# Both heads' probability transposes ahead of the next score products in an attention loop

## The chip, the cores and the metric

The kernel runs on one core of a Trainium2 chip. The metric is the device time of one execution in microseconds (us), as the median of several. A core has a matrix engine (TensorE, PE in the profile; its weight loads are PEld), a vector engine (VectorE, DVE), a scalar engine (ScalarE, ACT) and GpSimd (POOL), and a queue that starts transfers (SyncE, SP). Each engine works through its own instructions in the order in which they are written, and waits on semaphores for the others. TensorE runs at one of two clocks, 1.2 GHz (shown as 0.50) or 2.4 GHz (shown as 1.00).

## What is computed

Two layers on 1024 tokens of width 256 (4 batches of 256). Each layer adds an attention-like step and a mixture of experts. The change lies in the second layer's attention, with 8 heads of 32 rows for each batch; queries come from the normalised residual `x`, keys and values from the context:

```python
def _L1_xattn_ref(q, k, v, gamma):
    qh = q.reshape(B, h, dq, Lq)
    kh = k.reshape(B, h, dq, Lk)
    vh = v.reshape(B, h, dv, Lk)
    qk = jnp.einsum('bhdq,bhdl->bhql', qh, kh) * scale
    sm = jax.nn.softmax(qk, axis=-1)
    ret = jnp.einsum('bhql,bhdl->bhdq', sm, vh)
    return gamma * ret.reshape(B, Dv, Lq)

x = x + _L0_xattn_ref(_layernorm(x), ctx)
x = x + _L0_ffn_ref(_layernorm(x), ...)
x = x + _L1_xattn_ref(_layernorm(x), ctx, ctx, gamma)
x = x + _L1_ffn_ref(_layernorm(x), ...)
```

## The kernel before

The tokens are held as 8 tiles of 128 rows (`x_sb`). One program runs the four steps one after the other: the first attention, the first mixture of experts (`tiles(L0)`), the second attention, the second mixture of experts (`tiles(L1)`). Nothing reorders the work: each engine's order is the order of the code in its block, and only semaphores tie the engines together.

The second attention has 32 heads, four to a tile of `x_sb`. TensorE has four kinds of work for them.

- `scores(p)` (L1377) makes the scores of the two heads 2p and 2p+1 into two of the banks 0 to 3. Before it overwrites a bank it waits on `p_raw` until the exponentials of the heads two steps back, up to 2p-3, have read theirs.
- `turn_p(g)` (L1389) transposes the exponentials of head g, four transposes of 128x128, into bank 4 (even head) or 5 (odd head). It waits on `p_raw` for the exponentials of head g, and on `pT_ready` until ScalarE has copied head g-2 out of the same bank.
- `values(t)` (L1400, L1408) spreads the reciprocal sums of tile t and multiplies the transposed exponentials with the values, into bank 6 or 7. It waits on `inv_ready` for the reciprocals and on `pT_ready` for the copies of the tile's four heads.
- `turn_rows` and the router's products (L1172, L1217) of the second mixture of experts follow the last heads.

ScalarE does, in this order for each head g: copy head g's transposed exponentials out of its bank (L676), then the exponentials of head g+3 (L668); at three places two normalisations of later queries stand in between (L549). Exponentials of head g wait for VectorE's negated maximum (`att_nm`, L1002).

VectorE takes the maximum of each head once its scores are there (four heads ahead). After the third head of a tile it writes out the tile before (L1013, L1015, L1017, which wait for that tile's values), after the fourth it takes the reciprocals (L1009). In between it combines rows of the first mixture of experts (L971, the early tiles only) and takes statistics (L731) or normalises finished tiles (L739). GpSimd computes reciprocal deviations beside it.

The TensorE loop is the last in the code below: for p from 0 to 15 it has the transposes of head 2p, the scores of step p+2 (while there are some), the transposes of head 2p+1, and at every second p the values of the tile before.

Of the kernel before, what the change touches and what calls it, by code (L numbers as in the profile page):

```python
# [48 lines left out]

def mk_xattn_ffn(nc, x, ctx, ctxT, router_w0, router_b0, w_gu0, w_dn0, gamma, router_w1, w_gu1, w_dn1, out):  # L50
    NT, _, H = x.shape
    C = H // P
    n_tok = NT * P
# [11 lines left out]
    with ExitStack() as es:  # L65
# [129 lines left out]

        at = 0
        _, at = part(at, (L1.S + L1.E) * L1.stride)
        vT, at = part(at, NB * C * H)
        vT = vT.rearrange("p (b k n) -> p b k n", b=NB, k=C)
# [240 lines left out]
        def _(pool):  # L440
# [84 lines left out]
            def deviations(i):  # L525
                _, tiles, asked, _ = chains[i]
                a, b = tiles[0], tiles[-1] + 1
                pool.wait_ge(stats_ready, i + 2)
                inverse_deviation(nc.gpsimd, link, tiles, SCALE if asked else 1.0)
                link(nc.gpsimd.tensor_tensor(nmr[:, a:b], mv[:, a:b, 0], rstd[:, a:b], ALU.mult))  # L530
                nc.gpsimd.tensor_scalar(nmr[:, a:b], nmr[:, a:b], -1.0, None, ALU.mult).then_inc(rstd_ready, 1)
# [567 lines left out]
        def _(pe):  # L1099
# [268 lines left out]
            def scores(p):  # L1368
                t = p // 2
                pe.wait_ge(kv_in[t // 2], 32)  # L1370
                pe.wait_ge(q_ready, t + 1)
                if p >= 2:
                    pe.wait_ge(p_raw, 4 * (p - 1))
                for q in range(2):
                    for g in (2 * p, 2 * p + 1):
                        rows = slice(g % HPT * HEAD, (g % HPT + 1) * HEAD)
                        ins = T.matmul(bank[g % 4][:, q * H:(q + 1) * H], xn[rows, t, q * P:(q + 1) * P], k_sb[rows, t, :],  # L1377
                                       start=True, stop=True, tile_position=(g % HPT * HEAD, 0))
                        if q == 1:
                            ins.then_inc(s_done, 1)  # L1380

            def turn_p(g):

                pe.wait_ge(p_raw, 2 * g + 2)
                if g >= 2:
                    pe.wait_ge(pT_ready, g - 1)
                for k in range(2):
                    for q in range(2):
                        ins = T.transpose(bank[4 + g % 2][:, (2 * k + q) * P:(2 * k + q + 1) * P],  # L1389
                                          pr_sb[:, g % 4, q, k * P:(k + 1) * P], ident[:])  # L1390
                ins.then_inc(tp_done, 1)

            def values(t):

                pe.wait_ge(inv_ready, t + 1)
                if t >= 2:
                    pe.wait_ge(att_ready, t - 1)
                for q in range(2):
                    for h in range(HPT):
                        T.matmul(bank[6 + t % 2][h * HEAD:(h + 1) * HEAD, H + q * P:H + (q + 1) * P],  # L1400
                                 inv_sb[:, t % 2, q, h:h + 1].broadcast_to([P, HEAD]), ident[:], start=True, stop=True,
                                 tile_position=(0, h * HEAD))
                pe.wait_ge(pT_ready, HPT * (t + 1))
                for k in range(2):
                    for h in range(HPT):
                        rows = slice(h * HEAD, (h + 1) * HEAD)
                        at = (t % 2) * P + h * HEAD
                        ins = T.matmul(bank[6 + t % 2][rows, 0:H], vT[:, t // 2, k, at:at + HEAD], pT_sb[:, (HPT * t + h) % (2 * HPT), k, :],  # L1408
                                 start=(k == 0), stop=(k == 1), tile_position=(0, h * HEAD))
                ins.then_inc(av_done, 1)  # L1410
# [2 lines left out]
            scores(1)  # L1413
            for p in range(nheads // 2):
                turn_p(2 * p)
                if p + 2 < nheads // 2:
                    scores(p + 2)
                turn_p(2 * p + 1)
                if p >= 2 and p % 2 == 0:
                    values(p // 2 - 1)  # L1420
            pe.wait_ge(p_raw, 2 * (nheads - 2))
# [65 lines left out]
```

## Time and profile before

| | us |
|---|---|
| median of 3 runs | 434.37 (434.23 to 435.19) |
| profiled execution, its own time | 434.23 |
| its span, first to last instruction | 432.5 |
| TensorE busy | 347.3 (80%) |
| VectorE busy | 264.0 (61%) |
| ScalarE busy | 195.2 (45%) |
| GpSimd busy | 166.2 (38%) |

The attention of the second layer lies between 248 and some 321 us of the span. Stretches are given in us from the span's start. The share of busy time is an average over stages with different limits, so the stage has to be read by itself. A row of a timeline has the start, the time to the end of the last instruction merged into it, engine, line, operation, and in square brackets the engine's idle time before it and what ended it. The clock is the granted TensorE clock, 1.00 or 0.50, or a value between where a stretch holds both.

### The profile page before, as it was taken

How to read it: one execution, taken by the hardware profiler on the slowest of the kernel's cores; microseconds unless marked ns; L12 is line 12 of the kernel's file. 1: busy time of each engine (PE TensorE's matmuls, PEld its weight loads, DVE VectorE, ACT ScalarE, POOL GpSimd, SP SyncE). 2: the span in 40 equal slices, each digit the busy share in tenths (PEclk: the TensorE clock that was granted, in tenths of full speed). 3: DMA queues.
4: the chain of work that ended last, by engine and by line, in shares of the span. 5: the costliest groups of instructions: out<-in, count | busy, mean ns of one | idle time of the engine just before them, and what ended most of it. 6: DMA issues, size and time to landing. Idle time of an engine off the chain costs nothing.

```text
span 432.5 us, 8046 instructions
## 1 busy us (share of the span) xinstructions
PE 347.3 (80%) x2303; PEld 194.0 (45%) x2303; DVE 264.0 (61%) x733; ACT 195.2 (45%) x453; POOL 166.2 (38%) x274
## 2 busy tenths in 40 slices
PE   0003398789999999999999169698885799999897
PEld 0001184434545554545455146465563344444354
DVE  3998948635555555555545877657578645555274
ACT  1341244355555555555542157678942255454010
POOL 2000301377666666666632023221130366773100
PEclk9999999999999999999999655769987799999999
DMA  7999995077232233234543888100002122331341
GB/s 244 371 239 306 258 257 151 1 234 207 91 100 86 87 97 99 86 88 110 169 164 120 338 256 219 31 0 2 2 2 98 36 83 90 100 97 50 114 167 49
DMA packets 28295, 57.30 MB, mean 132 GB/s; under 512 B 3806, under 2 KB 12734, under 8 KB 28254
## 3 DMA queue, kind: packets, MB, share of 16 engines
q1 hardware_dynamic: 20110, 37.85, 29.9%
q0 software_dynamic: 6528, 17.83, 13.5%
q10 hardware_dynamic: 1616, 1.11, 0.8%
q8 instruction: 21, 0.34, 0.4%
q14 instruction: 20, 0.16, 0.1%
HBM read 44.72 MB, written 12.06 MB: 131 GB/s over the span
## 4 chain that ended last, share of the span: by engine, by line
PE 67%; DVE 18%; issue 6%; DMA 4%; POOL 3%; ACT 1%; DVEq 0%; SPq 0%; POOLq 0%
PE bank L1299 21%; PE bank L1328 13%; PE bank L1310 5%; PE bank L1178 5%; PE bank L1377 4%; PE bank L1290 4%; PE bank L1389 3%; DMA xg<-m_xn,tab 2%; DVE x_sb L971 2%; PE bank L1217 2%; DVE st L731 2%; PE bank L1191 2%; PE bank L1408 2%; DMA x_sb<-x 2%; DVE att_nm L1002 1%
## 5 line engine op out<-in xcount | busy, mean ns | idle before, releaser
L1299 PE MATMUL bank<-arena,xT 128*64 x272 | 111.2, 491 | 1.1 <-ACT xT L630 1.1
L1302 PE MATMUL bank<-xn,xT 128*64 128x384 f32 (+1 forms) x272 | 111.2, 491 | 0.0
L515 POOL DMA_INDIRECT xg<-m_xn,tab x68 | 66.0, 971 | 62.5 <-PE bank L1290 30.6
L504 POOL DMA_INDIRECT m_ys<-ysb,dest x68 | 67.1, 986 | 38.8 <-DVE ysb L943 22.0
L1328 PE MATMUL bank<-arena,hT 96*64 (+1 forms) x272 | 70.5, 381 | 1.7 <-DVE hT L929 1.5
L1331 PE MATMUL bank<-xn,hT 96*64 96x256 f32 (+1 forms) x272 | 70.6, 381 | 0.0
L623 ACT ACTIVATE xn<-arena 128x768 f32 (+1 forms) x68 | 56.3, 828 | 22.0 <-issue 21.9
L955 DVE TENSOR_TENSOR hh<-sg,bank 128x192 f32<-128x192 f32 (+1 forms) x71 | 24.8, 349 | 60.4 <-ACT sg L646 60.4
L1328 PEld LDWEIGHTS bank<-arena,hT 96*64 96x64 f32 (+1 forms) x272 | 34.7, 135 | 39.1 <-issue 28.7
L630 ACT ACTIVATE xT<-bank 128x256 f32<-128x256 f32 x71 | 27.2, 384 | 48.1 <-PE bank L1290 47.9
L923 DVE COPY xn<-arena 96x512 f32 (+1 forms) x68 | 29.3, 431 | 23.8 <-issue 23.8
L1299 PEld LDWEIGHTS bank<-arena,xT 128*64 128x64 f32 x272 | 31.4, 136 | 23.0 <-issue 13.8
L318 POOL TENSOR_SCALAR ve<-mv 128x2 f32<-128x2 f32 (+1 forms) x7 | 1.3, 192 | 100.5 <-DVE mv L734 100.5
L646 ACT ACTIVATE sg<-bank 128x192 f32<-128x192 f32 (+1 forms) x71 | 23.2, 327 | 32.1 <-PE bank L1302 29.5
L943 DVE COPY ysb<-bank 128x256 f32<-128x256 f32 x68 | 28.9, 424 | 14.2 <-PE bank L1331 10.0
L668 ACT ACTIVATE arena<-bank,att_nm 128x256 f32<-128x256 f32 x64 | 29.8, 479 | 11.5 <-DVE att_nm L1002 11.5
L1331 PEld LDWEIGHTS bank<-xn,hT 96*64 96x64 f32 (+1 forms) x272 | 34.7, 135 | 0.0
L1002 DVE TENSOR_REDUCE att_nm<-bank 128x2 f32<-128x512 f32 x32 | 20.8, 674 | 19.7 <-PE bank L1377 19.5
L1302 PEld LDWEIGHTS bank<-xn,xT 128*64 128x64 f32 x272 | 31.4, 136 | 0.0
L1310 PEld LDWEIGHTS bank<-ident,hh 128*96 128x96 f32 (+1 forms) x142 | 12.3, 125 | 40.7 <-issue 37.9
L1310 PE MATMUL bank<-ident,hh 128*96 128x128 f32 (+1 forms) x142 | 29.8, 292 | 0.5 <-DVE hh L955 0.5
L929 DVE COPY hT<-bank 96x256 f32<-96x256 f32 (+1 forms) x71 | 29.3, 413 | 1.1 <-PE bank L1310 1.1
(179 smaller groups left out, 551.2 us busy)
## 6 DMA issues: line engine op xcount, KB each, us to landing
arena<-w_gu SPq DMA_DIRECT2D x3, 3456.0 KB, 29.7
arena<-w_dn SPq DMA_DIRECT2D x3, 1728.0 KB, 33.6
arena<-m_ys SPq DMA_DIRECT2D x8, 512.0 KB, 5.6
arena<-w_gu SPq DMA_DIRECT2D x2, 1408.0 KB
m_xn<-xn SPq DMA_DIRECT2D x2, 1024.0 KB, 11.0
arena<-m_ys SPq DMA_DIRECT2D x8, 256.0 KB, 3.7
arena<-w_dn SPq DMA_DIRECT2D x2, 704.0 KB
arena<-w_gu SPq DMA_DIRECT2D x1, 1152.0 KB, 11.6
```

What stands on the lines that cost most here:

```text
L504: nc.gpsimd.indirect_dma_start(out=ys_d[L.name], out_offset=bass.IndirectOffsetOnAxis(ap=dest[:, s:s + 1], axis=0), in_=ysb[:, s % BUFS, : ...
L515: nc.gpsimd.indirect_dma_start(out=xg[:, b, :], out_offset=None, in_=xn_d[L.name], in_offset=bass.IndirectOffsetOnAxis(ap=d["tab"][:, s:s ...
L623: nc.scalar.activation(second[L.name][0][:, s % 2, :], arena[:, bass.ds(off, L.gu)], ACT.Copy).then_inc(m["gu_second"], 1)
L668: nc.scalar.activation(pr_sb[:, g % 4, q, :], bank[g % 4][:, q * H:(q + 1) * H], ACT.Exp, bias=nm[:, g % 4, q:q + 1], accum_out=sum_sb[:, ...
L923: V.tensor_copy(second[L.name][1], arena[0:L.J, bass.ds(off + L.gu, 2 * H)]).then_inc(m["dn_second"], 1)
L929: V.tensor_copy(hT[0:L.J, s % 2].rearrange("p a m -> p (a m)"), bank[4 + s % 2][0:L.J, 0:2 * P]).then_inc(m["hT_copied"], 1)
L943: V.tensor_copy(ysb[:, s % BUFS, :], bank[6 + s % 2][:, 0:H]).then_inc(m["y_copied"], 1)
L1299: T.matmul(bank[2 + s % 2][0:BLOCK, 0:2 * J2], xT[:, s % 2, c, 0:BLOCK], arena[:, bass.ds(off + c * 2 * J2, 2 * J2)], start=(c == 0), stop ...
L1302: return T.matmul(bank[2 + s % 2][BLOCK:P, 0:2 * J2], xT[:, s % 2, c, BLOCK:P], gu2[:, s % 2, cols], start=(c == 0), stop=(c == C - 1), ti ...
L1310: ins = T.transpose(bank[4 + s % 2][0:L.J, a * P:(a + 1) * P], hh[:, s % 2, a * L.J:(a + 1) * L.J], ident[:])
L1328: T.matmul(bank[6 + s % 2][0:BLOCK, 0:H], hT[0:L.J, s % 2, a, 0:BLOCK], arena[0:L.J, bass.ds(off + L.gu + a * H, H)], start=(a == 0), stop ...
L1331: ins = T.matmul(bank[6 + s % 2][BLOCK:P, 0:H], hT[0:L.J, s % 2, a, BLOCK:P], dn2[:, a * H:(a + 1) * H], start=(a == 0), stop=(a == 1), ti ...
```

## The change

In the TensorE loop, the transposes of the odd head stand directly behind those of the even head, ahead of the scores of step p+2.

```diff
             for p in range(nheads // 2):
                 turn_p(2 * p)
+                turn_p(2 * p + 1)
                 if p + 2 < nheads // 2:
                     scores(p + 2)
-                turn_p(2 * p + 1)
                 if p >= 2 and p % 2 == 0:
                     values(p // 2 - 1)
```

Nothing else changes: the other engines' instructions and their order are the same, and so are all waits.

TensorE's order from the values of one tile (L1400, L1408) to those of the next, before; L1389 are transposes, four to a head, L1377 the scores of two heads:

```order
L1400 MATMUL bank<-ident,arena 32x128 x8
L1408 MATMUL bank<-arena 32x256 x8
L1389 MATMUL bank<-ident,arena 128x128 x4
L1377 MATMUL bank<-arena,xn 128x256 x4
L1389 MATMUL bank<-ident,arena 128x128 x8
L1377 MATMUL bank<-arena,xn 128x256 x4
L1389 MATMUL bank<-ident,arena 128x128 x4
```

The same place in the changed kernel:

```order
L1400 MATMUL bank<-ident,arena 32x128 x8
L1408 MATMUL bank<-arena 32x256 x8
L1389 MATMUL bank<-ident,arena 128x128 x8
L1377 MATMUL bank<-arena,xn 128x256 x4
L1389 MATMUL bank<-ident,arena 128x128 x8
L1377 MATMUL bank<-arena,xn 128x256 x4
```

Between the values and the first scores now stand eight transposes instead of four, and between the second scores and the next values none instead of four.

TensorE's order ahead of the first values (tile 0), with the waits, before; bank4 holds head 4, bank5 head 5, banks 0 and 1 the scores of heads 8 and 9, one half of the queries after the other:

```order
L1389 MATMUL bank4<-ident,arena 128x128 [waits pT_ready,p_raw]
L1389 MATMUL bank4<-ident,arena 128x128 x3
L1377 MATMUL bank0<-arena,xn 128x256 [waits p_raw,q_ready,kv_in1]
L1377 MATMUL bank1<-arena,xn 128x256
L1377 MATMUL bank0<-arena,xn 128x256
L1377 MATMUL bank1<-arena,xn 128x256
L1389 MATMUL bank5<-ident,arena 128x128 [waits pT_ready,p_raw]
L1389 MATMUL bank5<-ident,arena 128x128 x3
L1400 MATMUL bank6<-ident,arena 32x128 [waits inv_ready]
```

The same place in the changed kernel:

```order
L1389 MATMUL bank4<-ident,arena 128x128 [waits pT_ready,p_raw]
L1389 MATMUL bank4<-ident,arena 128x128 x3
L1389 MATMUL bank5<-ident,arena 128x128 [waits pT_ready,p_raw]
L1389 MATMUL bank5<-ident,arena 128x128 x3
L1377 MATMUL bank0<-arena,xn 128x256 [waits p_raw,q_ready,kv_in1]
L1377 MATMUL bank1<-arena,xn 128x256
L1377 MATMUL bank0<-arena,xn 128x256
L1377 MATMUL bank1<-arena,xn 128x256
L1400 MATMUL bank6<-ident,arena 32x128 [waits inv_ready]
```

Head 5's transposes, with their wait on `pT_ready`, have moved from behind the scores of heads 8 and 9 to ahead of them.

## Rows read from the trace of the kernel before

**Rows 1.** Page, 40 equal slices: granted TensorE clock, in tenths of full speed.

```profile
PEclk9999999999999999999999655769987799999999
```

**Rows 2.** Stretches by tile: busy time per engine (count), clock, DMA share, GB/s.

```profile
276.33:287.05 10.72, 10.72 (x64) 6.72 (x65) 5.66 (x14) 6.96 (x25) 3.91 (x21) 0.50 0.01 2
...
301.66:308.38 6.72, 5.83 (x64) 3.92 (x65) 4.53 (x11) 5.81 (x21) 2.71 (x14) 1.00 0.01 2
```

**Rows 3.** Chain that ended last, one tile: start, us, what.

```profile
301.66 0.64 PE bank L1400 x16
...
303.76 1.11 PE bank L1377 x8
304.87 0.67 DVE att_nm L1002
...
307.53 0.68 DVE att_nm L1002
```

**Rows 4.** Timeline of TensorE at the high clock: start, us, line, operation, idle before.

```profile
301.66 0.64 PE L1400 MATMUL bank<-ident,arena 128*32 128x128 f32 x16 [1.16 <-DVE arena L1009]
...
304.75 1.09 PE L1389 MATMUL bank<-ident,arena 128*128 128x128 f32 x8
305.77 1.13 PE L1377 MATMUL bank<-arena,xn 32*128 32x256 f32 x8
...
308.38 0.64 PE L1400 MATMUL bank<-ident,arena 128*32 128x128 f32 x16 [0.89 <-DVE arena L1009]
...
315.37 0.65 PE L1400 MATMUL bank<-ident,arena 128*32 128x128 f32 x16 [1.85 <-DVE arena L1009]
```

**Rows 5.** Timeline of TensorE in the first tiles, same columns.

```profile
254.12 1.11 PE L1389 MATMUL bank<-ident,arena 128*128 128x128 f32 x4 [3.81 <-ACT arena L668]
...
261.07 1.97 PE L1389 MATMUL bank<-ident,arena 128*128 128x128 f32 x8
262.97 2.08 PE L1377 MATMUL bank<-arena,xn 32*128 32x256 f32 x8
...
266.02 1.08 PE L1400 MATMUL bank<-ident,arena 128*32 128x128 f32 x16
...
276.33 1.08 PE L1400 MATMUL bank<-ident,arena 128*32 128x128 f32 x16 [3.30 <-DVE arena L1009]
```

**Rows 6.** Timelines of VectorE, then of ScalarE, in the first tiles.

```profile
259.95 0.69 DVE L1002 TENSOR_REDUCE att_nm<-bank 128x2 f32<-128x512 f32 x1
...
270.44 0.69 DVE L1002 TENSOR_REDUCE att_nm<-bank 128x2 f32<-128x512 f32 x1 [2.12 <-PE bank L1377]
...
261.58 1.08 ACT L549 ACTIVATE xn<-x_sb,nmr,rstd 128x256 f32<-128x256 f32 x2
262.57 0.58 ACT L676 ACTIVATE arena<-bank 128x512 f32<-128x512 f32 x1
```

**Rows 7.** Stretches by clock, columns as in rows 2.

```profile
248.00:268.40 20.40, 16.48 (x96) 11.00 (x96) 17.01 (x38) 14.26 (x46) 6.78 (x30) 0.50 0.84 239
268.50:273.00 4.50, 4.50 (x36) 3.06 (x32) 2.42 (x6) 3.53 (x12) 0.37 (x2) 1.00 0.57 129
...
276.30:288.90 12.60, 12.57 (x92) 8.04 (x96) 6.03 (x14) 8.84 (x30) 5.30 (x27) 0.50 0.01 2
289.00:316.20 27.20, 22.07 (x248) 14.85 (x244) 17.43 (x42) 22.15 (x78) 4.87 (x25) 1.00 0.01 2
316.30:319.60 3.30, 3.30 (x23) 2.49 (x16) 1.64 (x4) 1.34 (x3) 2.08 (x11) 0.50 0.00 0
```

**Rows 8.** Timeline of VectorE in the tile of 276.33.

```profile
282.20 0.69 DVE L1002 TENSOR_REDUCE att_nm<-bank 128x2 f32<-128x512 f32 x1 [4.77 <-PE bank L1377]
...
285.76 0.19 DVE L1009 RECIPROCAL arena<-arena 128x8 f32<-128x8 f32 x1
```

**Rows 9.** Behind the attention: six products (timeline), twenty-four later (chain).

```profile
334.16 5.49 PE L1178 MATMUL bank<-arena 128*128 128x512 f32 x6
...
403.69 10.50 PE bank L1178 x24
```

## The prediction, written before the changed kernel was run

> **What bounds the kernel now.** I read the clock line of the page first, then busy times in stretches cut at each tile of the attention, then the chain of waits through one tile, then the timelines of the engines there. The clock line [rows 1] shows TensorE at full speed nearly everywhere; the one long exception is slices 22 to 31, which hold the attention. The change touches only that stage, from the first score products (248 us) to the last tile's output.
>
> I call the time from the value products of one tile to those of the next a pass. Seven passes lie between tile 0 and tile 7. The stretches [rows 2] show two kinds. One pass took 10.72 us with TensorE busy for all of it at clock 0.50 (1.2 GHz): there TensorE is the bound. Others, at clock 1.00 (2.4 GHz), took 6.72 us with TensorE busy for 5.83 of it [rows 2], or 6.99 us (308.38 to 315.37 [rows 4]): something else is the bound.
>
> The chain through one of these [rows 3] names it. It is a ring. Value products (L1400, L1408) begin at 301.66; after them come the four transposes of one head (L1389, until 303.76), then the score products (L1377), which end at 304.87. VectorE then takes a maximum (L1002), the three steps of the tile's output, a normalisation and a second maximum (307.53), and the reciprocals (L1009), on which the next value products wait until 308.38. So TensorE has 3.2 us of the ring (301.66 to 304.87) and VectorE 3.5 us (304.87 to 308.38). The other transposes and the second score products run on TensorE beside VectorE's part; TensorE then stands idle for 0.89 us (308.38), 1.16 us (301.66) and 1.85 us (315.37) ahead of the values [rows 4]. That slack is on TensorE, but in the wrong half of the ring.
>
> **The change part by part.** No instruction is added or removed. In each of 14 loop steps the odd head's four transposes move from behind the score products to ahead of them; in the last two steps there are no scores and nothing changes. Both kinds of work wait for the same exponentials (p_raw): scores(p+2) needs those of head 2p+1, and so does turn_p(2p+1). The transposes have one wait more, the copy of head 2p-1 out of the same bank (pT_ready). That wait now stands ahead of the scores, and behind the scores stand VectorE's maxima.
>
> *Price of one group of transposes.* Eight begin at 304.75 and the scores behind them begin at 305.77 [rows 4]: 1.02 us for two groups, so 0.51 us for one at the high level. At the low level eight begin at 261.07 and the scores behind them at 262.97 [rows 5]: 1.90 us, so 0.95 us for one.
>
> *Up to values 0.* TensorE works without a gap from 254.12 to the values at 266.02, at the low level [rows 5]. The third score products come 0.95 us later, and so does what VectorE does behind them without a gap: a maximum, a combine and the next maximum (259.95 [rows 6]), whose exponential on ScalarE is followed by two normalisations (261.58) and only then by the copy of head 3 (262.57) [rows 6]. That copy therefore ends at about 262.57 + 0.58 + 0.95 = 264.1. Head 5's transposes, now ahead of the scores, wait for it. TensorE reaches them after five groups and two scores, at 254.12 + 5 x 0.95 + 2 x 2.0 = 262.9, so 1.2 us are lost here. Then 0.95 for the group and 2.0 for the scores (from 262.97, 2.08 with their end [rows 5]) put values 0 at 267.1 instead of 266.02: **+1.1 us**.
>
> *Pass 0 (266.02 to 276.33, 10.3 us).* Its ring has a longer VectorE half, since another combine stands in it; so it is bound by the ring and the moved group is on it. If the clock rises as soon after values begin as it did (from 266.02 to between 268.4 and 268.5 [rows 7]), one group at the high level is added, 0.51 us. If it stays low until the scores are done, the head of the pass is 2.7 for values, 1.9 for two groups and 2.0 for scores, 6.6 us instead of the 4.4 that it took (values at 266.02, maximum behind the scores at 270.44 [rows 6]): +2.2 us. I take the middle, **+1.4 us**: values 1 at about 278.8.
>
> *Pass 1 (10.72 us).* TensorE stands idle ahead of it for 3.30 us [rows 5], and for longer in the changed order, because the second group of transposes has moved out of that idle time; so I expect it at the low level again. TensorE is full in it: the maximum behind the scores began at 282.20, and the reciprocals ran at 285.76, over a microsecond before the values that they release at 287.05 [rows 8]. Later scores by 0.95 us are still covered: **0**. Without that cover it would be 0.95.
>
> *Passes 2 to 5.* The ring binds; 0.51 us each, four times: **+2.0 us**. Head 2p-1's copy is out by then: its transposes are now earlier than before. The last pass ends the same work and keeps its length.
>
> The order alone thus gives 1.1 + 1.4 + 2.0 = **+4.5 us**.
>
> *The clock.* The extra 0.51 us of each ring is also 0.51 us more of idle TensorE: 1.40, 1.67, 1.40 and 2.36 us ahead of values, where it was 0.89, 1.16, 0.89 and 1.85 [rows 4] (0.89 stood there twice, at 308.38 and one tile before 301.66). Before, the clock stayed at 1.00 through the idle times of 0.89 and 1.16, and was at 0.50 after those of 1.85 and 3.30 [rows 4, 5, 7]. 1.40 lies nearer to 1.16, and 1.67 nearer to 1.85. And what comes just ahead of the idle time is now score products instead of transposes: from 254.12 to 266.02 TensorE did nothing but these two, without a gap, and stayed at the low level until values came [rows 5, 7]. So I take one more pass at the low level. It costs the 10.72 us of [rows 2] less the 6.99 + 0.51 = 7.50 us of a high pass [rows 4]: **+3.2 us**. That nothing falls is the lower end (0), that three passes more do is the upper (+9.6).
>
> On such waits the Trainium skill, "TensorE: Matmul & The Clock Gate", section "HAM oscillation — how this bites in real kernels", tells of a kernel whose TensorE waits once in every pass of its loop and therefore begins every pass at the low clock. [...] This trace agrees at 315.37 and differs at 301.66 and 308.38, where the wait of 1.16 and 0.89 us came and the clock held.
>
> *Behind the attention* the work is the same and begins later by the same amount. One term is open: six products at 334.16 took 5.49 us at the low level, where 24 of them at 403.69 took 10.50 at the high one [rows 9], so they could cost 2.6 us if the clock is high when they come. Moving them gives no reason for either; I take 0 and leave 2.9 us each way to the bounds.
>
> **Sum.** The profiled execution took 434.23 us, the span 432.5 and 1.7 around it. 434.23 + 4.5 + 3.2 = 441.9. It is 0.14 under the median of the runs (434.37), so I say 442.0 for the median.
>
> **The rivals.**
> - *The order costs, the clock holds.* For it: idle times of 1.16 us left the clock alone, and 1.40 is not far from that. Time: 434.4 + 4.5 = 438.9; if pass 1 also gets the high level in its middle, as pass 2 did before, up to 3 us come off, to 436.
> - *Two or more extra passes fall to 1.2 GHz.* For it: 1.67 lies close to 1.85, and scores ahead of the wait. Against: after 287.05 the clock was back within 2 us of values. Two give 445.1, three 448.3, all four 451.5.
> - *The other side: the low stretches go away.* TensorE's clock was 0.50 from 276.30 to 288.90, and from 316.30 to 319.60 with TensorE busy all of the 3.30 us [rows 7]. In the changed order values, two groups and scores stand together behind each wait; if the clock is high when values 1 begin and holds from there on, pass 1 takes 7.5 us instead of 10.72, the short stretch gives back half of its 3.30, and pass 0's term is its lower end. Then 434.4 + 1.1 + 0.5 - 3.2 + 2.0 - 1.6 = 433.2. It is decided at values 1, by the clock there. Against it stands an idle time of more than 3.30 us just ahead.
> - *Nothing moves.* The moved group fits into TensorE's idle time of 0.9 us and more in a pass. Against: that idle time lies behind the scores in the ring, and the group now stands ahead of them. 434.4.
>
> **How the numbers follow.** Forecast (one extra low pass) 0.33; clock holds 0.27; two or more 0.31; nothing moves 0.05; the gain 0.04. A measurement of this kernel can tell about 0.2% from no change, 0.87 us. Slower has the first three, 0.91; same 0.05; faster 0.04. The range runs from 437.0 (the clock holds, and some of pass 1 is won back) to 448.5 (three extra passes): outside lie the last two cases (0.09), a little of the second case and about 0.07 for more than three passes.
>
> **What the profile after would show.** Values 0 near 267.1 with a wait of about 1.2 us for ScalarE's copy three lines of work earlier; values 1 near 278.8; high passes of 7.2 to 7.5 us whose first maximum begins 0.5 us later after the values than before; idle times ahead of values of 1.4 to 1.7 us; one more pass of over 10 us at clock 0.50. The forecast is wrong if high passes keep 6.7 to 7.0 us (then the ring is not what I say), or if the number of low passes differs: each is worth 3.2 us.

## The result, and the profile after

| | before | changed |
|---|---|---|
| median of 4 runs each, us | 434.3 (432.83 to 435.19) | 440.52 (438.98 to 441.39) |
| ratio | | 1.015 (95% interval 1.0121 to 1.0179) |
| profiled execution, us | 434.23 | 440.37 |
| its span, us | 432.5 | 438.6 |

The change costs 6.2 us. The forecast was 442.0, with 437.0 to 448.5 for the range. Runs more than 1.5% above the fastest of their kernel count as slow and are left out of the ratios, which below concerns two of e3's twelve.

The page's clock line of the changed kernel answers to [rows 1]:

```profile
PEclk9999998899999999999999556698996799999999
```

Two things are to be seen in it: another low place within the attention (the 8 at the 28th place), and two slices of 8 at the 7th and 8th place, far ahead of anything that was changed. The second differs between executions: of two further profiles of the unchanged kernel (below) one has an 8 at the 8th place too. With it differs the start of the attention: 249.54 us here, 248.10 in the profile before, 249.81 and 248.46 in the further two. So the two kernels are compared stage by stage, and best between executions in which the clock rose and fell alike ahead of the attention.

The stretches of the changed kernel, cut at the start of the attention and at each tile's values, answer to [rows 2]. The columns are as there: the stretch, its length, busy time of TensorE, weight loads, VectorE, ScalarE and GpSimd, then the clock. The last row is the low place inside pass 4:

```profile
249.54:268.68 19.14, 14.21 (x64) 9.46 (x65) 13.77 (x32) 12.41 (x40) 5.09 (x26) 0.50 0.84 236
268.68:279.13 10.45, 6.75 (x67) 4.45 (x65) 8.75 (x21) 6.46 (x21) 2.38 (x10) 0.83 0.39 90
279.13:288.91 9.78, 8.03 (x64) 5.36 (x65) 4.76 (x13) 5.92 (x21) 3.22 (x17) 0.74 0.01 3
288.91:296.66 7.75, 6.06 (x64) 3.89 (x64) 4.52 (x11) 6.68 (x23) 2.73 (x14) 1.00 0.00 0
296.66:304.09 7.43, 5.87 (x64) 3.91 (x64) 4.76 (x13) 5.82 (x21) 0.49 (x3) 1.00 0.01 2
304.09:312.87 8.78, 7.31 (x64) 4.82 (x64) 4.52 (x11) 5.93 (x21) 2.74 (x14) 0.81 0.01 2
312.87:320.31 7.44, 4.81 (x57) 3.24 (x57) 4.72 (x12) 5.83 (x21) 0.49 (x3) 1.00 0.00 1
320.31:325.22 4.91, 2.96 (x44) 2.14 (x44) 2.22 (x7) 2.95 (x8) 2.84 (x14) 1.00 0.00 0
304.70:308.00 3.30, 3.30 (x28) 2.01 (x16) 0.49 (x1) 2.21 (x9) 2.29 (x12) 0.50 0.00 0
```

The same stretches of the kernel before, in its second profile (e9 below). Its attention began at 249.81, its clock fell ahead of it at 243.7 us and rose at 271.0, where the changed kernel's did so at 243.2 and 270.5:

```profile
249.81:267.73 17.92, 14.11 (x64) 9.59 (x64) 14.71 (x34) 12.10 (x38) 4.87 (x25) 0.50 0.85 240
267.73:278.38 10.65, 7.34 (x65) 4.68 (x64) 7.80 (x20) 6.68 (x23) 2.85 (x11) 0.82 0.41 108
278.38:286.69 8.31, 7.14 (x64) 4.48 (x65) 4.77 (x13) 5.93 (x21) 3.23 (x17) 0.83 0.01 3
286.69:293.41 6.72, 6.09 (x64) 3.97 (x65) 4.53 (x11) 6.68 (x23) 2.73 (x14) 1.00 0.00 0
293.41:300.40 6.99, 5.83 (x64) 3.92 (x64) 4.76 (x13) 5.82 (x21) 0.49 (x3) 1.00 0.01 2
300.40:307.12 6.72, 5.83 (x64) 3.91 (x64) 4.53 (x11) 5.82 (x21) 2.74 (x14) 1.00 0.01 2
307.12:314.11 6.99, 4.81 (x56) 3.23 (x56) 4.71 (x12) 5.82 (x21) 0.48 (x3) 1.00 0.00 1
314.11:319.04 4.93, 2.97 (x45) 2.15 (x45) 2.23 (x7) 2.96 (x8) 2.85 (x14) 1.00 0.00 0
```

Row by row the changed kernel is longer by 1.22, -0.20, 1.47, 1.03, 0.44, 2.06, 0.45 and -0.02 us, 6.45 in all. Its span is longer by 438.6 - 432.3 = 6.3, and behind the attention both need 113.3 to 113.4 us. Against this execution, then, the whole loss lies in the attention. Against the profile that the prediction was worked from it does not: there the attention took 72.11 us (248.10 to 320.21) and the rest 112.29, so the changed kernel (75.68 and 113.38) loses 3.57 us in the attention, 1.44 by its later start and 1.09 behind it. What repeats in every profile of the two kernels is the time from the first scores to values 0 (17.92 before, 19.13 or 19.14 changed) and the lengths of passes 3 and 5 (6.99 before, 7.43 or 7.44 changed); passes 0 to 2 go with the moment at which the clock rises.

A pass at the high clock shows the ring with its added group. From the chain of the changed kernel, pass 3, answering to [rows 3]:

```profile
296.66 0.64 PE bank L1400 x16
...
298.17 1.03 PE bank L1389 x8
299.20 1.11 PE bank L1377 x8
300.31 0.67 DVE att_nm L1002
...
304.09 0.64 PE bank L1400 x16
```

[rows 3] are of pass 4, whose VectorE half is another. The same pass 3 in the chain of the kernel before:

```profile
294.67 0.64 PE bank L1400 x16
...
296.18 0.59 PE bank L1389 x4
...
297.88 0.67 DVE att_nm L1002
...
301.66 0.64 PE bank L1400 x16
```

Eight transposes of 1.03 us are on the chain where four of 0.59 us were, and VectorE's maximum begins 3.65 us after the values instead of 3.21. From that maximum to the next values it is 3.78 us in both.

TensorE's timeline of the changed kernel, in the places that the prediction named; it answers to [rows 4, 5]. In brackets stands the idle time ahead and what ended it:

```profile
263.43 1.11 PE L1389 MATMUL bank<-ident,arena 128*128 128x128 f32 x4
265.66 1.09 PE L1389 MATMUL bank<-ident,arena 128*128 128x128 f32 x4 [1.11 <-ACT arena L676]
266.67 2.08 PE L1377 MATMUL bank<-arena,xn 32*128 32x256 f32 x8
268.68 1.08 PE L1400 MATMUL bank<-ident,arena 128*32 128x128 f32 x16
...
288.91 0.64 PE L1400 MATMUL bank<-ident,arena 128*32 128x128 f32 x16 [1.75 <-DVE arena L1009]
...
291.41 0.63 PE L1389 MATMUL bank<-ident,arena 128*128 128x128 f32 x4 [0.41 <-ACT arena L676]
...
294.21 0.63 PE L1389 MATMUL bank<-ident,arena 128*128 128x128 f32 x4 [0.52 <-ACT arena L676]
...
304.09 0.64 PE L1400 MATMUL bank<-ident,arena 128*32 128x128 f32 x16 [1.42 <-DVE arena L1009]
...
312.87 0.64 PE L1400 MATMUL bank<-ident,arena 128*32 128x128 f32 x16 [1.47 <-DVE arena L1009]
...
320.31 0.64 PE L1400 MATMUL bank<-ident,arena 128*32 128x128 f32 x16 [2.48 <-DVE arena L1009]
```

The wait of head 5's transposes on ScalarE's copy is there (1.11 us at 265.66). Two such waits that I had not expected stand at 291.41 and 294.21, in pass 2. ScalarE's timeline shows what is ahead of the copy at the first of these:

```profile
289.70 1.08 ACT L549 ACTIVATE xn<-x_sb,nmr,rstd 128x256 f32<-128x256 f32 x2
290.68 0.59 ACT L676 ACTIVATE arena<-bank 128x512 f32<-128x512 f32 x1
```

Two normalisations of later queries, as ahead of the copy of head 3 [rows 6], then the copy that the odd head's transposes wait for. ScalarE then works on without a gap, so the second wait is of the same origin; but it lies behind the scores that VectorE's output waits for, and the chain of this pass runs through the first wait alone.

### The profile page after: what moved, and what is told of

Same layout as the page of the kernel before. It is cut to its first block, busy times and chain, and to the rows that moved or that the text cites. A ratio compares the mean times of both kernels' runs of the same rounds, so it can differ in the third digit from the quotient of the medians.

```text
span 438.6 us, 8046 instructions
## 1 busy us (share of the span) xinstructions
PE 344.7 (79%) x2303; PEld 193.1 (44%) x2303; DVE 264.1 (60%) x733; ACT 195.2 (44%) x453; POOL 167.1 (38%) x274
## 3 DMA queue, kind: packets, MB, share of 16 engines
q10 hardware_dynamic: 1616, 1.11, 0.9%
## 4 chain that ended last, share of the span: by engine, by line
PE 66%; DVE 20%; issue 6%; ACT 3%; POOL 3%; DMA 2%; DVEq 0%; SPq 0%; ACTq 0%; POOLq 0%
PE bank L1299 21%; PE bank L1328 13%; PE bank L1310 5%; PE bank L1178 5%; PE bank L1290 4%; DVE x_sb L971 3%; PE bank L1389 2%; PE bank L1377 2%; DVE st L731 2%; PE bank L1217 2%; PE bank L1191 2%; DVE att_nm L1002 2%; DMA x_sb<-x 2%; PE bank L1408 1%; PE bank L1145 1%
## 5 line engine op out<-in xcount | busy, mean ns | idle before, releaser
L668 ACT ACTIVATE arena<-bank,att_nm 128x256 f32<-128x256 f32 x64 | 29.9, 480 | 17.9 <-DVE att_nm L1002 17.9
```

What stands on the lines that cost most here:

```text
L668: nc.scalar.activation(pr_sb[:, g % 4, q, :], bank[g % 4][:, q * H:(q + 1) * H], ACT.Exp, bias=nm[:, g % 4, q:q + 1], accum_out=sum_sb[:, ...
```

## The experiments

The theory is the prediction's: a ring of values, transposes, scores, VectorE's output and reciprocals sets the pace, the moved group lengthens it by its own time where it stands between values and scores, one wait on ScalarE's copy is added, and the clock takes the rest. All ratios below are to the kernel before on the same chip.

**Odd steps alone (e1).** Only the scores that directly follow the values get the group ahead of them.

```diff
                 turn_p(2 * p)
+                if p % 2:
+                    turn_p(2 * p + 1)
                 if p + 2 < nheads // 2:
                     scores(p + 2)
-                turn_p(2 * p + 1)
+                if p % 2 == 0:
+                    turn_p(2 * p + 1)
```

> Only the odd loop steps have both groups of transposes ahead of the scores; these are the scores that follow the values of a tile directly. Theory (the ring of values, one more group, scores, VectorE's output and reciprocals, next values): four high passes longer by some 0.5 us each, values 0 not delayed since head 5's transposes stay behind their scores, the rest by the clock; 2.5 to 3.5 us over the kernel before, about 437 to 438 us. Rival (what costs is that the moved group left TensorE's idle time ahead of the values, and that scores stand there instead): that place is unchanged here, so under 1 us over the kernel before.

Measured: 438.88 us, ratio 1.0075 (1.0051 to 1.0099), 3.3 us by the ratio; the median itself lies 0.9 above the 438 expected. TensorE's timeline of e1, one pass:

```profile
297.99 0.64 PE L1400 MATMUL bank<-ident,arena 128*32 128x128 f32 x16 [1.22 <-DVE arena L1009]
...
299.42 1.09 PE L1389 MATMUL bank<-ident,arena 128*128 128x128 f32 x8
...
305.41 0.64 PE L1400 MATMUL bank<-ident,arena 128*32 128x128 f32 x16 [1.60 <-DVE arena L1009]
```

The pass takes 7.42 us; the next two took 7.16 and 7.43. All three are 0.43 or 0.44 longer than before, at the high clock. Values 0 came 18.09 us after the first scores, so the first stage is nearly free in this version. The rival, which left this place at no cost, falls. The clock stayed at 1.00 from 285.8 to 319.8 us, through waits of 1.60, 1.22, 1.60 and 1.32 us.

**Even steps alone (e2).** Only the scores right ahead of the values' wait get the group ahead of them; the test in the diff of e1 is turned round.

> Only the even loop steps have both groups ahead of the scores; these are the scores that stand right ahead of the values of a tile. Theory of the ring: the group is not between values and the scores that VectorE waits for, so high passes keep 6.7 to 7.0 us; only values 0 come 1 us later, for ScalarE's copy; 0 to 1.5 us over the kernel before. Rival (scores instead of transposes ahead of the idle time): most of the 6 us, and high passes of over 7.2 us.

Measured: 436.74 us, ratio 1.0054 (1.0023 to 1.0084). From TensorE's timeline:

```profile
300.91 0.64 PE L1400 MATMUL bank<-ident,arena 128*32 128x128 f32 x16 [0.78 <-DVE arena L1009]
...
307.63 0.64 PE L1400 MATMUL bank<-ident,arena 128*32 128x128 f32 x15 [0.51 <-DVE arena L1009]
```

This pass is 6.72 us, and those around it 6.99, exactly those of the kernel before: transposes moved here cost the ring of these passes nothing, although scores now stand ahead of the wait. Values 0 came 19.14 us after the first scores, as in the changed kernel: the wait on ScalarE's copy belongs to the even steps. The 2.2 us are more than the 0 to 1.5 expected. The profile is of one of the short runs (434.54): its attention took 1.96 us more than that of e9, 1.22 of it up to values 0 and the rest in passes 0 to 2, and began 1.46 us earlier. The runs reach from 434.46 to 440.19 us, and where the long ones lose it can't show.

**The opposite move (e3).** In the odd steps the scores come first, directly behind the values.

```diff
+                if p % 2 and p + 2 < nheads // 2:
+                    scores(p + 2)
                 turn_p(2 * p)
-                if p + 2 < nheads // 2:
+                if p % 2 == 0 and p + 2 < nheads // 2:
                     scores(p + 2)
                 turn_p(2 * p + 1)
```

> The opposite move: in the odd steps the scores stand ahead of both groups, directly behind the values. Theory of the ring: each ring-bound pass is shorter by one group, 0.5 us, so 6.2 to 6.5 us in the high ones, and pass 0 by 0.5 to 1; 2 to 4 us under the kernel before, about 431 us. Rival (TensorE's order here does not matter as long as its work fills its idle time): within 1 us of the kernel before.

Measured: 432.21 us, ratio 0.9926 (0.9903 to 0.9948), faster than the kernel before. From TensorE's timeline:

```profile
298.67 0.64 PE L1400 MATMUL bank<-ident,arena 128*32 128x128 f32 x16
...
305.17 0.64 PE L1400 MATMUL bank<-ident,arena 128*32 128x128 f32 x16
```

The pass is 6.50 us and no idle time stands ahead of the values of tiles 2 to 5 any more. The gain of 0.49 and 0.22 us in passes 3 and 4 is less than a whole group. The chain through such a pass shows why; it no longer runs through VectorE, but through TensorE's own work and ScalarE's exponentials (L668) ahead of the second scores:

```profile
301.24 1.04 PE bank L1389 x8
...
302.71 0.67 ACT arena L668 x3
...
303.52 1.13 PE bank L1377 x8
```

That the order matters in this direction too speaks for the ring.

**The idle time filled (e4).** The changed kernel, with transposes of the unit matrix into the tile's own bank while it waits.

```diff
             def values(t):
+                if t >= 2:
+                    pe.wait_ge(att_ready, t - 1)
+                for i in range(8 if 1 < t < 7 else 0):
+                    T.transpose(bank[6 + t % 2][:, H:H + P], ident[:], ident[:])
                 pe.wait_ge(inv_ready, t + 1)
```

> The changed kernel with eight transposes of the unit matrix (1.0 us at the high clock) into the tile's own bank just ahead of the wait for the reciprocals, for tiles 2 to 6; they are overwritten by the values. They fit in the idle time of 1.4 to 1.8 us. Theory (a pass of 8.78 us is one with the clock at 0.50 for part of it, because TensorE stood idle): no pass between values 2 and 6 over 7.8 us, 1 to 2 us under the changed kernel. Rival (the fall does not come from the idle time, or the fall costs nothing): the same as the changed kernel or longer.

Measured: 439.05 us, ratio 1.008 (1.0058 to 1.0103), against 1.015 (1.0121 to 1.0179) without the filling. Its stretches for passes 3 and 4:

```profile
297.43:304.86 7.43, 6.90 (x74) 4.77 (x73) 4.58 (x13) 5.75 (x21) 0.49 (x3) 1.00 0.00 0
304.86:312.01 7.15, 6.89 (x73) 4.77 (x73) 4.52 (x11) 5.82 (x21) 2.70 (x14) 1.00 0.01 2
```

Pass 4 takes 7.15 us at clock 1.00 instead of 8.78 at 0.81. The order is the changed one, the ring has its longer length (7.43, 7.15), and only the fall is gone. Without the filling pass 4 took 8.78 us in all three profiles with this order there (the changed kernel, e7 and e8). So the idle time brought the fall, and the fall cost 1.6 us. Two things stay open. Pass 2 took 7.94 us, over the 7.8 expected. And the span of this profile, 438.4 us, is hardly under the 438.6 of the changed kernel: it began 0.4 us later and took 0.6 more behind the attention, so the gain rests on the ratios, and 1.6 us are only half of the 3.0 between them.

**The same for tile 1 of the kernel before (e6).** The same lines, with 24 transposes for tile 1 alone.

> The kernel before with twenty-four transposes of the unit matrix (3.1 us at the high clock) ahead of the wait of tile 1, where TensorE stood idle for 3.30 us and the clock was low for the 12.6 us after; they are overwritten by the values. If the low stretch comes from that idle time, pass 1 takes about 7.2 us instead of 10.72: 2 to 3.5 us under the kernel before, about 431.5 us. If the clock goes its own way, the same 434.4 us or a little longer.

Measured: 432.59 us, ratio 0.9948 (0.9917 to 0.9979). From its timeline of TensorE (L1398 the filling, L1404 the values):

```profile
274.55 2.78 PE L1398 MATMUL bank<-ident 128*128 128x128 f32 x24
278.01 0.64 PE L1404 MATMUL bank<-ident,arena 128*32 128x128 f32 x16 [0.68 <-DVE arena L1009]
...
285.05 0.64 PE L1404 MATMUL bank<-ident,arena 128*32 128x128 f32 x16 [1.21 <-issue]
```

Pass 1 is 7.04 us, where it was 10.72 [rows 2], and the clock stays high through it, where it was low when values 1 began in all three profiles of the kernel before. So that low stretch, too, comes from the wait ahead of it. How much there is to win differs: in e9 that pass took 8.31 us without any filling. Behind it the clock fell at 318.1 and 324.9 us, as it did at 316.3 and 329.9 in the kernel before; that these falls are the price of the filling is not shown.

**The first stage (e7).** The changed kernel with the order of before in step 2 alone.

```diff
                 turn_p(2 * p)
-                turn_p(2 * p + 1)
+                if p != 2:
+                    turn_p(2 * p + 1)
                 if p + 2 < nheads // 2:
                     scores(p + 2)
+                if p == 2:
+                    turn_p(2 * p + 1)
```

> The changed kernel with the order of before in step 2 alone (head 5's transposes behind their scores). Theory: the 1.1 us of idle TensorE ahead of head 5's transposes goes, and values 0 come 17.9 us after the first scores, as before the change, instead of 19.1; later passes keep the longer ring (7.4 us), so 1 us or so under the changed kernel, 439 to 440 us. Rival (the delay of values 0 comes from the groups in steps 0 and 1): 19.1 us still.

Measured: 439.96 us, ratio 1.0127 (1.0089 to 1.0165), which does not stand clear of the changed kernel. The stage is plainer. From TensorE's timeline:

```profile
264.08 2.08 PE L1377 MATMUL bank<-arena,xn 32*128 32x256 f32 x8
266.09 1.11 PE L1389 MATMUL bank<-ident,arena 128*128 128x128 f32 x4
267.14 1.08 PE L1400 MATMUL bank<-ident,arena 128*32 128x128 f32 x16
```

The first scores began at 248.99, so values 0 come after 18.15 us instead of 19.14: 1.0 us is back by that one step, and the 1.11 us of idle time are gone. The total hardly shows it, since passes 0 to 2 took 10.93, 10.53 and 8.08 us in this profile, 1.56 more than in the changed kernel's, as the clock, once fallen at 276.9, rose only at 290.5.

**The changed kernel again (e8), the kernel before twice more (e9, e10).** Nothing edited.

> The changed kernel again, unaltered, for a second profile: which of its stages repeat. Theory: values 0 at 19.1 us after the first scores and high passes of 7.4 us repeat; which pass holds the low stretch may differ, and so may the start of the attention (249.5 here, 248.1 before), since nothing ahead of it was changed.

> The kernel before again, unaltered, for a second profile. If the 1.4 us by which the attention began later in the changed kernel is a difference between executions, this one may begin anywhere from 248 to 251 us; if it belongs to the change, it begins at 248.1 again. The stages of the attention (17.9, 10.3, 10.7, 7.6, 7.0, 6.7, 7.0, 4.8 us) repeat where the clock does.

> The kernel before a third time, with the same question: does the attention begin at 248.1, and do the stages repeat?

Measured: the changed kernel 441.25 us, ratio 1.0159 (1.0127 to 1.0191). Its attention began at 249.60, and its stages were 19.13, 10.52, 9.82, 7.74, 7.43, 8.78, 7.43 and 4.92 us, those of the first profile within 0.1. The kernel before, one execution each, took 434.05 us with a start at 249.81 (its rows stand above), and 434.56 with a start at 248.46 and stages of 17.92, 10.09, 10.72, 7.51, 6.99, 6.72, 6.99 and 4.95. So the start differs between executions of the same kernel by up to 1.7 us, and pass 1 of the kernel before comes in two lengths, 8.31 and 10.72 us, by where the clock rises. Neither may be laid to the change.

**A version that beats both (e5).** The opposite move with twelve transposes of the unit matrix ahead of the waits of tiles 1 and 7.

> The opposite move (scores first in the odd steps) with twelve transposes of the unit matrix (1.5 us at the high clock) ahead of the waits of tiles 1 and 7, where that order left TensorE idle for 1.98 and 1.95 us and the clock fell a little later; they are overwritten by the values. If those falls come from the idle time, pass 1 shrinks from 7.89 to about 7 us and the clock holds through the router's products: 1 to 4 us under the opposite move alone, about 429 us. If not, the same 432 us.

Measured: 430.0 us (427.69 to 431.6), ratio 0.9879 (0.9848 to 0.9909). From its timeline of TensorE:

```profile
277.54 1.47 PE L1398 MATMUL bank<-ident 128*128 128x128 f32 x12
279.12 0.64 PE L1404 MATMUL bank<-ident,arena 128*32 128x128 f32 x16
...
285.61 0.64 PE L1404 MATMUL bank<-ident,arena 128*32 128x128 f32 x16
```

Pass 1 is 6.49 us like the others. The second part of the expectation missed: the clock still fell behind the attention, at 323.8 us. That the filling adds to the order is not shown clear of noise: the interval touches that of e3, and pass 0 took 10.78 us against 9.75 there, as the clock rose only at 276.1.

## Why the prediction came out as it did

The sign, the ring and the total (+7.7 forecast, 6.2 measured) held; four of the terms behind the total did not. That the total came so near is in part luck. Against e9 pass 0 and the low pass were put 1.6 us too high each, pass 1 1.5 and pass 2 0.5 too low. Against the profile that the prediction started from, the attention grew by 3.57 us alone, and the other 2.5 came from stages that it had put at nothing.

- **The ring.** Right: e1 and e2 tell the two halves of the move apart. One group was sized at 0.51 us; passes 3 and 5 grew by 0.44 and 0.45, since on the chain eight transposes take 1.03 us where four took 0.59.
- **Up to values 0, +1.1.** Measured 1.22, with the wait on ScalarE's copy where it was placed (1.11 us against 1.2), and e7 gives back 1.0.
- **Pass 0, +1.4.** Missed. It took 10.45 and 10.52 us, where the three profiles before have 10.09 to 10.65. I took the middle between two times at which the clock could rise; it rose 1.9 us after values began, so at the lower end, and the row of one execution had hidden that this pass varies by half a microsecond anyway.
- **Pass 1, no cost.** The reasoning was for TensorE full at the low clock throughout. In the changed kernel the clock rose inside this pass (at 284.2) and it took 9.78 us: 0.94 less than [rows 2], 1.47 more than the execution that agrees with it ahead of the attention. The step that failed is taking 10.72 us as the length of this pass in the kernel before. Whether the order keeps the clock low for longer here stays open: from values 1 on it was low for 5.0 us in the changed kernel and 5.6 in e1, for 2.8 in e9 and 3.3 in e2, but for all of the pass in the other two profiles of the kernel before and in e7.
- **Pass 2, +0.51.** Mis-sized: 1.03 (6.72 to 7.75). The sentence that failed is that head 2p-1's copy "is out by then": two normalisations stand ahead of ScalarE's copy there, and the odd head's transposes, with the scores behind them, wait 0.41 us in the ring (and 0.52 beside it). The 6.72 is from e9; in the first profile this pass began at the low clock and took 7.62.
- **One more low pass, +3.2.** That the idle time brings a fall is right (e4), the size was not: pass 4 held 3.4 us at the low clock, not all of itself, and that cost 1.6 us (8.78 against 7.15). Reading a whole low pass from [rows 2] made the price double; the pass of over 10 us at clock 0.50 that the prediction named as its sign did not appear. The other reason given, scores in place of transposes ahead of the wait, is not shown: e2 has them there, ahead of waits of 0.51 and 0.78 us, and its clock stayed at 1.00 from 281.8 to 326.0 us.
- **Which idle time brings the fall.** The likeliest was that ahead of values 4, put at 1.67 us, by nearness to 1.85. The fall did come there, but the wait was 1.42 us, and none came behind 1.75, 1.47 and 2.48, nor behind 1.60 in e1; the kernel before fell behind 1.85 and 1.84 in two executions and held behind 1.84 in the third. So the length of one wait does not decide, the nearest row was no guide, and the right place was luck.
- **Behind the attention, 0.** It took 113.38 us in the changed kernel and 112.29, 113.26 and 112.45 in the three profiles before: 0.1 to 1.1 more, within the 2.9 left to the bounds, and not shown to come from the change.

The rival with every pass at the low clock fell: of the four passes one held a low stretch, so a wait in each pass did not bring a fall in each. The Trainium skill, "TensorE: Matmul & The Clock Gate", section "HAM oscillation — how this bites in real kernels", tells of a kernel that begins every pass at the low clock, behind a wait that is longer than the work of a pass. The trace shows something else: the clock fell behind the wait of values 4 alone (1.42 us, 0.50 from 304.7) and held behind those of values 3, 5 and 6 (0.77, 1.47 and 2.48). The case is not the same either, as TensorE is busy for 4.8 to 7.3 us of each of these passes, more than it waits.

The gain by a clock that stays high did not come by the change itself, but e6 shows that the gain is there (7.04 us in pass 1, where the kernel before took 8.31 or 10.72).

Open stays what decides between an idle time that brings a fall and a longer one that does not, what lengthens pass 1, and why e2's runs spread over 5.7 us.

## What to carry to other kernels

Where an engine has slack in a pass, ask in which half of the ring the slack lies: work moved from behind a consumer's input to ahead of it is paid in each pass (0.44 us here), though the engine's own busy time hardly changes, and the opposite move may be a gain (e3). Of a moved step, look at every wait that it carries along, and at what the engine that ends it has queued ahead in each pass, not only in the first. And take a stage's length from more than one execution before costing against it: here a pass of 10.72 us was one of 8.31 in the next profile of the same kernel.

## What was not expected of the hardware

Filling TensorE's wait with products that nobody reads made kernels faster: 0.9948 of the kernel before for one wait of 3.3 us. And TensorE's clock is not told by its busy time: the first stage ran it without a gap for 11.9 us (254.12 to 266.02 [rows 5]) at 0.50, while four passes of e1, each with a wait of 1.2 to 1.6 us, kept 1.00.
